# GpSimd builds half of the second weight, in a head of the program put in another order

## What was changed

The first half batch's encoding moves from the masking rounds into the first weight's turning. The second tile's first layer goes to a bank of its own (psB). The second half batch is encoded in two slots of the second weight's turning and during the second tile's second layer, which now stands in the head. VectorE builds row blocks 0 to 3 of the second weight, GpSimd 4 to 7. GpSimd's exponential for the S4D factors waits until the second tile's second layer is done, and the token groups come later. Four mask and weight blocks are loaded ahead of the parameters, and six masks can be in flight instead of three. `exp`, `ts` and `tt` (GpSimd), `build`, `encode`, `low`, `finish` and `z_low` are as before.

```diff
+    LEAD = 4
+    HEAD_SLOTS = (10, 13)
...
+        MB = 6
+        mk = [w2[1][:, 2 * n:2 * n + 2, :].rearrange("p a b -> p (a b)").bitcast(I32) for n in range(4)] + \
+             [s32[1][:, :, :].rearrange("p a b -> p (a b)").bitcast(I32),
+              z_parts[:, :, :].rearrange("p a b -> p (a b)").bitcast(I32)]
         tok_heads = tok[:, :, :, :].rearrange("p b c (a h) -> p (b c) a h", a=2)
         x_nat = U[0:H2, :, :, :].rearrange("p a b c -> p (a b c)")
         ai_nat = Yb[0:H2, 0, :, :, :].rearrange("p a b c -> p (a b c)")
...
         def group_of(g, j):
-            if isinstance(g, int) and g >= NB - 1:
-                return NB - 1 if (g, j) == (NB - 1, 1) else None
-            return g if j == 3 else None
+            if not isinstance(g, int):
+                return g - 1 if j == 3 else None
+            return {(NB - 2, 1): NB - 3, (NB - 2, 3): NB - 2, (NB - 1, 1): NB - 1}.get((g, j))
         def whole(eng, tile):
-            for j in range(TILES):
...
                 after(pe, mask_read, r - 1)
                 pe.matmul(psA[:, r % 2, 0:32], blocks[:, :], mred[:, r % 2, :], start=True, stop=True)\
                     .then_inc(mask_spread, 1)
-                if r == 0:
+                if r == LEAD:
                     turn_parameters()
-                if r < KT - 1:
-                    gather(0, r + 1, 0)
             pe.wait_ge(mask_read, KT)
             pe.wait_ge(w1_squared, KT)
             pe.matmul(psA[:, 0, 0:KT], ones[:, :], squares[:, 0, :], start=True, stop=True).then_inc(sum_spread, 1)
             pe.wait_ge(centred, KT)
-            pe.wait_ge(mask_read, KT)
...
+            def encoded_product(h, k):
+                if h == 0:
+                    pe.wait_ge(hi_ready, k + 1)
+                    pe.wait_ge(lo_ready, k + 1)
+                product1(0, h, k, psA)
+            def next_gather(m):
+                if m < KT - 1:
+                    gather(0, m + 1, 0)
+            turn_weights(0, lambda r: w1_nat[:, r, :], lambda m: None, next_gather, encoded_product)
+            for h in range(2):
+                layer1(0, 1, 1, h, psB)
+            spread_sum(1, sq8[:, :], psT)
+            def before_w2(m):
+                if m == 0:
+                    pe.wait_ge(w2_built, 4)
+                if m == KT:
+                    pe.wait_ge(w2_rest_built, 4)
+                if m == 2:
+                    pe.wait_ge(h1_ready, 4)
+            def second_gather(m):
+                if m in HEAD_SLOTS:
+                    gather(1, HEAD_SLOTS.index(m), 1)
+            pe.wait_ge(w_scaled[1], 1)
+            pe.wait_ge(z_turned, 32)
+            turn_weights(1, w2_nat, before_w2, second_gather, lambda h, k: product2(h, k, (z_hi, z_lo)))
+            rest = KT - len(HEAD_SLOTS)
+            for h in range(2):
+                layer2(1, h, z_last, lambda k: gather(1, len(HEAD_SLOTS) + rest * h // 2 + k // 2, 1)
+                       if k % 2 == 0 and k // 2 < rest // 2 else None)
...
-                elif m == 8:
-                    ortho_square(0)
-                elif m == 11:
-                    std(0, 0, 0)
-                elif m == 13:
-                    ortho_square(1)
+                if m < KT - 1:
+                    gathered(m + 1)
+                if m < KT:
+                    high(m, 0, m, scanned, m)
+                if m in (4, 7, 11, 13):
+                    ortho_square((4, 7, 11, 13).index(m))
                 weights_high_part(0, w1, m)
-            for r in range(2, 6):
+            rows_high(0, 0, 0, 0, 0)
+            ortho_square(4)
+            std(0, 0, 0, spare)
+            rows_high(0, 0, 1, 1, 1)
+            ortho_square(5)
+            std(1, 0, 0, spare)
+            std(0, 1, 1, spare)
+            normalised(0, 0)
+            for r in range(6, KT):
                 ortho_square(r)
+            act.wait_ge(base_ready, 1)
+            act.activation(zr, tmp[0], ACT.Sin)
+            act.activation(zi, tmp[0], ACT.Sin, scale=0.5).then_inc(sines, 1)
+            std(1, 1, 1, spare)
+            act.wait_ge(w_scaled[1], 1)
+            for m in range(2 * KT):
+                weights_high_part(1, w2, m)
+                if m == 2:
+                    normalised(1, 1)
+                if m in HEAD_SLOTS:
+                    gathered(KT + HEAD_SLOTS.index(m))
+                if m - 1 in HEAD_SLOTS:
+                    d = HEAD_SLOTS.index(m - 1)
+                    high(KT + d, 1, d, scanned, KT + d)
+            for d in range(len(HEAD_SLOTS), KT):
+                gathered(KT + d)
+                high(KT + d, 1, d, scanned, KT + d)
             def tile(g, j):
                 i, q, kind = TILES * g + j, 2 * g + j // 2, makes(g, j)
...
-                    if s == 0:
-                        dve.wait_ge(mask_spread, r + 1)
-                        after(dve, masked, r - 1)
-                        dve.tensor_scalar(bmask[:, r % 2, :], psA[:, r % 2, 0:32], 0.0, None, ALU.is_gt)\
-                            .then_inc(mask_read, 1)
-                    elif r < KT - 1:
-                        mask_sum(r + 1)
-                return step
+            mask_sum(1)
             for r in range(KT):
-                encode(0, r, 0, None, between_encoding(r))
+                dve.wait_ge(mask_spread, r + 1)
+                after(dve, masked, r - 1)
+                dve.tensor_scalar(bmask[:, r % 2, :], psA[:, r % 2, 0:32], 0.0, None, ALU.is_gt)\
+                    .then_inc(mask_read, 1)
+                if r < KT - 2:
+                    mask_sum(r + 2)
                 dve.wait_ge(mask_read, r + 1)
                 dve.wait_ge(ld_w[r], 16)
                 wr = w1_nat[:, r, :].rearrange("p (b w) -> p b w", w=32)
...
                                          in1=bmask[:, r % 2, :].unsqueeze(2).to_broadcast([P, 32, 32]),
                                          op0=ALU.mult, op1=ALU.mult, accum_out=sums[:, r:r + 1])\
                     .then_inc(masked, 1)
-                low(r, 0, r)
                 dve.wait_ge(masked, r + 1)
                 dve.tensor_scalar(nmean[:, r:r + 1], sums[:, r:r + 1], -1.0 / D, None, ALU.mult)\
                     .then_inc(mean_ready, 1)
+            encode(0, 0, 0, None)
...
-                if m == 3:
-                    one_hot(1, 1)
-                    dve.wait_ge(ld_sc, 16)
-                    dve.tensor_scalar(sc28[:, :], sc[:, :], 2.0 ** -28, None, ALU.mult).then_inc(nibbles, 1)
-                elif m == 5:
-                    dve.wait_ge(ld_pk, 16)
-                    dve.tensor_scalar(w2hi_i, w2hi_i, 0x88, None, ALU.bitwise_xor).then_inc(nibbles, 1)
-                elif m == 7:
-                    rows_low(0, 0, 0)
-                elif m == 9:
-                    statistics(0, 0)
-                elif m == 13:
-                    normalise(0, 0, rowcoef[:, 0:1])
-                    residual(0, 0, 0)
-            def between_w2(slot_in, slot_out):
-                def step(m):
...
+            def second_encode(d):
+                encode(1, d, 1, None)
+            def between_w2(m):
+                if m == 7:
+                    z_low(1)
+                elif m == 13:
+                    finish(0, 0, 0)
+                if m - 1 in HEAD_SLOTS:
+                    second_encode(HEAD_SLOTS.index(m - 1))
+                elif m - 2 in HEAD_SLOTS:
+                    d = HEAD_SLOTS.index(m - 2)
+                    low(KT + d, 1, d)
+            weights_low(0, w1, between)
+            flip_nibbles()
+            rows_low(0, 0, 0)
+            statistics(0, 0)
+            low_nibbles()
+            normalise(0, 0, rowcoef[:, 0:1])
+            residual(0, 0, 0)
+            residual(0, 0, 1)
+            statistics(1, 0)
+            rows_low(1, 1, 1)
+            statistics(0, 1)
+            high_nibbles()
+            normalise(1, 0, None)
+            build(0)
+            build(1)
+            normalise(0, 1, rowcoef[:, 1:2])
+            residual(1, 1, 0)
+            residual(1, 1, 1)
+            statistics(1, 1)
+            z_low(0)
+            build(2)
+            dve.wait_ge(w2_squared, KT)
+            link(dve.tensor_scalar(sq8[:, :], sc[:, :], 8.0, None, ALU.mult))
+            link(dve.tensor_tensor(sq8[:, :], sq8[:, :], sq8[:, :], ALU.mult))
+            dve.tensor_tensor(sq8[:, :], sq8[:, :], squares[:, 1, :], ALU.add).then_inc(cols_ready, 1)
+            build(3)
+            weight_scale(1)
+            normalise(1, 1, None)
+            dve.wait_ge(base_ready, 1)
+            dve.reciprocal(norm[:, :], norm[:, :]).then_inc(norm_ready, 1)
+            weights_low(1, w2, between_w2)
+            for d in range(len(HEAD_SLOTS), KT):
+                second_encode(d)
+                if d == 3:
+                    finish(0, 0, 1)
+                low(KT + d, 1, d)
+            one_hot(2, 0)
             def tile(g, j):
                 i, q, kind = TILES * g + j, 2 * g + j // 2, makes(g, j)
                 text, par = text_batch(g), (j // 2 + 1) % 2
...
```

(99 more changed lines are left out.)

146 lines of the change are left out of this document (47 added, 99 removed).

## The computation

```python
h = s4d_kernel(log_dt, x, B, inv_A_real, A_imag, 1024)               # (8, 128, 1024)
h = concat([h, decay_average(encode_trigrams(codebook, x_txt))], 1)  # (8, 640, 1024)
w1 = weight * block_mask
h = h + einsum('bsk,nk->bsn', layernorm(h), w1)
w2 = (nibbles(base_packed) - 8.0) * scales + w_ortho
h = h + einsum('bsi,oi->bso', layernorm(h), w2)
```

## Baseline

| what | before |
|---|---|
| median of 3 runs | 1034.31 us (1033.8 to 1036.01) |
| the profiled execution's own time | 1032.88 us |
| its span | 1031.2 us |
| PE busy | 947.7 us (92%) |
| DVE busy | 693.9 us (67%) |
| ACT busy | 455.6 us (44%) |
| POOL busy | 373.4 us (36%) |

### Profiler output for the unedited kernel

How to read it: one execution, slowest core, us unless ns; L and a number is a source line. 1 busy time by engine, 2 the same in 40 slices (tenths; PEclk the granted TensorE clock), 3 DMA queues, 4 the chain that set the end, 5 groups by cost and what they waited for, 6 DMA issues and landing times.

```text
span 1031.2 us, 14744 instructions
## 1 busy us (share of the span) xinstructions
PE 947.7 (92%) x4658; PEld 466.2 (45%) x4658; DVE 693.9 (67%) x1549; ACT 455.6 (44%) x780; POOL 373.4 (36%) x492
## 2 busy tenths in 40 slices
PE   3393589999999999999999999999999999999998
PEld 2151344544544454445445444544545444444443
DVE  6979978676677668676766776586768454444432
ACT  3783453434444444444444444444434455354321
POOL 3899689750192048007401910570084000000000
PEclk9997599999999999999999999999999999999999
DMA  8750122223222333332222224233222233322512
GB/s 270 257 148 13 28 66 63 67 62 67 62 67 61 77 69 88 73 74 66 61 66 61 66 61 94 58 82 87 61 61 62 62 79 90 78 62 62 123 42 62
DMA packets 184548, 81.39 MB, mean 79 GB/s; under 512 B 171840, under 2 KB 175040, under 8 KB 184512
## 3 DMA queue, kind: packets, MB, share of 16 engines
q1 hardware_dynamic: 184512, 80.94, 32.2%
HBM read 18.00 MB, written 20.97 MB: 38 GB/s over the span
## 4 chain that ended last, share of the span: by engine, by line
PE 47%; DVE 21%; ACT 10%; issue 8%; POOL 6%; DMA 4%; SPq 2%; DVEq 0%; ACTq 0%; POOLq 0%
PE psB L418 8%; PE psB L420 8%; PE psB L419 8%; PE psA L402 6%; PE psA L404 6%; PE psA L403 6%; DVE s L819 4%; DMA h_rows_lo<-s_lo 3%; DVE hrow L965 3%; PE psT L437 3%; ACT z L610 3%; DVE prod L811 2%; DVE s_lo L826 2%; DVE prod L807 2%; SPq L276 1%
## 5 line engine op out<-in xcount | busy, mean ns | idle before, releaser
L402 PE MATMUL psA<-w_hi,s_hi 128*128 128x512 f16 x640 | 243.6, 381 | 1.9 <-DVE w_lo L789 1.8
L404 PE MATMUL psA<-w_hi,s_lo 128*128 128x512 f16 x640 | 243.2, 380 | 0.0
L403 PE MATMUL psA<-w_lo,s_hi 128*128 128x512 f16 x640 | 243.2, 380 | 0.0
L418 PE MATMUL psB<-w_hi,z_hi 128*128 128x512 f16 x624 | 237.7, 381 | 3.7 <-DVE w_lo L789 3.7
L419 PE MATMUL psB<-w_lo,z_hi 128*128 128x512 f16 x624 | 237.7, 381 | 0.0
L420 PE MATMUL psB<-w_hi,z_lo 128*128 128x512 f16 x624 | 237.7, 381 | 0.0
L580 ACT ACTIVATE s_hi<-s 128x256 f16<-128x256 f32 x160 | 66.3, 414 | 236.5 <-DVE s L819 235.1
L610 ACT ACTIVATE z<-hrow,row_mean 128x1024 f32<-128x1024 f32 x80 | 91.9, 1148 | 137.6 <-DVE row_mean L946 69.5
L1284 POOL TENSOR_TENSOR zg<-zp,ones 128x80 f32<-128x80 f32 x16 | 6.1, 384 | 352.9 <-PE psT L437 352.8
L953 DVE SCALAR_TENSOR_TENSOR hrow<-psB,ws,hrow 128x512 f32<-128x512 f32 x80 | 59.7, 746 | 84.0 <-PE psB L420 83.8
L826 DVE TENSOR_TENSOR s_lo<-s,s_hi 128x256 f16<-128x256 f32 x160 | 85.3, 537 | 29.4 <-ACT s_hi L580 29.4
(11 more groups left out here) (207 smaller groups left out, 1335.4 us busy)
## 6 DMA issues: line engine op xcount, KB each, us to landing
out<-hrow SPq DMA_DIRECT2D x39, 512.0 KB, 3.1
tok<-in_L_attn_weight SPq DMA_DIRECT2D x8, 512.0 KB, 6.6
tok<-in_L_ffn_w_ortho SPq DMA_DIRECT2D x6, 512.0 KB, 4.2
w_hi<-in_L_ffn_base_packed SPq DMA_DIRECT2D x1, 2048.0 KB, 10.7
s<-in_L_attn_mask SPq DMA_DIRECT2D x3, 512.0 KB, 7.6
z_parts<-in_L_attn_mask SPq DMA_DIRECT2D x3, 512.0 KB, 6.2
idx<-in_x_txt SPq DMA_DIRECT2D x8, 129.0 KB, 3.3
idx<-in_x_txt SPq DMA_DIRECT2D x8, 128.0 KB, 3.2
```

Of the source, the lines that this page charges most:

```text
L402: pe.matmul(psA[:, h, :], hi, wh, start=(k == 0), stop=False)
L403: pe.matmul(psA[:, h, :], hi, wl, start=False, stop=False)
L404: mm = pe.matmul(psA[:, h, :], lo, wh, start=False, stop=(k == KT - 1))
L418: pe.matmul(psB[:, h, :], z_cols[0][:, k, :], wh, start=(k == 0), stop=False)
```

## A guess before measuring

The prediction took TensorE's waiting for VectorE in the head as the bound: second layer done at 151 us, plus 3, less 2, gave 152 against 155. It forecast 1031 us, 8 in 10 between 1018 and 1041.

## On the chip

Run time went up by 1.0%.

The kernel takes 1045.28 us (median of 4 runs, 1043.68 to 1048.24) where it took 1034.14 us before: a ratio of 1.0103, 95% interval 1.0086 to 1.0119. It is slower by 11.1 us. The profiled execution is the longest of the four, 1048.24 us, with a span of 1046.5 us, so its waits add up to somewhat more than the median shows. The median counts the profiled run, the ratio only the three timed ones; between kernels the two differ by up to 1.6 us, so where it matters both are given.

The account below looks back on a forecast made before the run.

Parts of the forecast that it names:

- Nothing behind the head: After the head: GpSimd's exponential is pushed later, but the first token group comes four tiles later, so no wait was expected.
- 152 against 155: End of the head: the work through the second tile's second layer counted as done at 152 us, against 155 before.
- losses of 3, less 2: Third tile may lose 3 us, lacking its own second layer to cover normalising; 2 us allowed back for overstated bubbles.
- 6 to 8 us leave VectorE: Second weight: four blocks at up to 1.90 + 1.20 us each move from VectorE to GpSimd, sparing VectorE 6 to 8 us.

## Looking back

### Why the prediction was wrong

**The main cause.** Of the 11.1 us, about 6.6 come from blocks of TensorE's instructions that arrive while DMAs turn the encoded text into rows (transposing DMAs). The change takes one batch more out of the loop, since the token groups come later. While the loop runs, no instruction block moves; out of the loop TensorE's program arrives in 16 KB blocks. One batch sooner than before, they fall 2.6 to 3.3 us behind the last encoded slice in three tiles of batches 6 and 7, while the transposes of its rows are under way. The transposes then land in about 5.1 and 4.7 us instead of 3.3 and 3.2, ScalarE gets the rows some 1.4 us later, and TensorE waits 2.3 us in each of the three tiles (6.9 us together, 1.7 before). Behind the third wait its granted clock is low for about 3.5 us, an estimated 1.7 us more. Putting 120 idle instructions into TensorE's program, where it waits anyway, moved the blocks: the waits fell to 1.7 us and the kernel from 1045.3 to 1038.7 us, with the rest of the change in place. In the two profiled executions, which lie further apart (15.3 us), 7.1 us come in this late stretch and the rest is there by the twenty-fourth tile.

The Trainium skill, "Runtime: NRT & Kernel Launch", section "Instruction fetch mechanics", says that instructions are refilled in 16 KiB blocks of 256 by the engine's sequencer over its own DMA queue, and that crossing into the next block is mostly hidden. The trace agrees on the size and the count (16 KB per 242 to 265 instructions) and on TensorE itself, which waits here for VectorE and not for instructions; the cost shows in another transfer, as the 1.5 to 1.8 us by which the transposes land later: in this, the measurement decides, and the crossing is not free.

**"Nothing behind the head" was the step that cost most.** The prediction counted to 155 us and took the remaining 880 us over from before. It asked only whether token groups would be waited for. They were not, as it said; but that they come later was bought by unrolling one more batch, and that has a price the sum had no term for.

**"152 against 155" was the step that failed in the head.** The prediction took TensorE's finished work as the measure: second layer done at 151 us plus losses of 3, less 2. That layer was in fact done at 147.6 us, sooner than forecast. But TensorE then ran out of work: the 3 us of loss in the third tile were 8.0 us of idle time between 156 and 182 us (1.1 before), from 150 to 300 us it was idle for 12.8 us where it had been for 3.2, and in a wait of 6.26 us up to 171.5 us its granted clock fell to 0.5 (1.2 of 2.4 GHz), where it stayed until 177.6 us. What counted was the third tile's rows, at the end of VectorE's and ScalarE's chain, and they came at 154.7 instead of 149.9 us. In the change and five variants of its head, all with the instruction blocks as they fall, the time goes with these rows: rows at 154.7, 152.4, 151.9, 150.4, 149.5 and 147.4 us, kernels of 1045.3, 1044.6, 1043.8, 1042.4, 1041.0 and 1039.0 us. With the second layer put back into the third tile TensorE's waits moved before 156 us and the time stayed (1044.6 us): the lead was in the wrong engine.

**Part of that delay is a load order.** The forecast had the first weight's turning end at 77 us with encoding steps of about 3 us. The steps were shorter, 2.6 us, but the turning began at 45.6 us and not at 42, after a wait of 5.42 us for a mask block, and went on to 79.5 us (the last low half), because ScalarE waited 4.74 us for a block of `ffn_w_ortho`. Its load stood in the queue behind a transpose that needs the last encoded slice, and that slice is now done at 66.9 us. With the load issued first the third tile's rows were where they had been before (149.5 us) and the kernel took 1041.0 us, 4.3 us less by the medians and 2.7 by the ratios. Up to some 2 us of that may lie behind the head, where its late waits were 4.9 us and not 6.9. Whether the rest adds up with the gain from shifted instruction blocks to the whole 11.1 us was not tried.

**GpSimd's blocks were priced well and valued badly.** Four operations of about 1.5 us per block, 24 us in all, were forecast, and 26 us measured (1.3 to 1.7 us each), up to 119 us where 115 was forecast; TensorE waited 0.85 us for them. But "6 to 8 us leave VectorE" was read from blocks that took 1.90 + 1.20 us, beside a busy GpSimd. With GpSimd idle a block takes VectorE 0.74 + 0.75 us. VectorE's four blocks beside GpSimd took 9.3 us together, and all eight alone 11.9 us: sharing spared it 2.6 us. With all eight on VectorE the kernel took 1042.4 us, no more than with GpSimd's help. The Trainium skill, "SBUF — State Buffer", section "SBUF: two separate sides", has VectorE and GpSimd share a port pair that one of them locks for a whole instruction, while the other blocks; the 1.78 us for an operation that takes 0.74 alone agrees with that, the trace does not show the lock.

**What held:** the second weight's turning began at 109 us (forecast 106; 108.8 before); the last six encoding steps took 2.57 us (about 3); no token group was waited for.

**What stays open.** Mending the head in three places (VectorE builds all blocks, encoding steps overlapped, the load first) gave 1039.0 us, 6.3 us less by the medians and 6.7 by the ratios. Alone they gave 2.9, 1.5 and 4.3 by the medians (8.7 together) and 1.4, 1.5 and 2.7 by the ratios (5.6), so whether they add up cannot be said. In that kernel the late waits are as in the change, 6.9 us where before had 1.7; that 5.2 us more is about its distance from before (4.7 us). Why one block holds the transposes up is not shown; the trace has only the gap, 1.5 us with at most 10 GB/s behind the block. Blocks that fall among transposes in earlier tiles were not taken apart.

### What to carry to other kernels

When a change moves iterations out of a loop, look at the instruction queue in the DMA view, before and after, and at which transfers the blocks fall among: the cost can lie hundreds of us from the edit, in code that is unchanged. Count a head by the moment when the slowest chain delivers what the steady part needs, not by how much of TensorE's work is done. And price an operation that is to move off an engine by its length with its neighbour idle; beside a busy neighbour the same operation looks twice as dear as it is.

### What was not expected of the hardware

- One 16 KB block of instructions, against 0.40 MB of other traffic in the same 5 us, went with transposes of 5.1 and 4.7 us instead of 3.3 and 3.2; without it, in the same tile, they were back at 3.3 and 3.2. Where the block came 2.0 us behind the last encoded slice and not 2.6, TensorE's wait was 0.42 us and not 2.28.
- The loop's 375 us from 290 to 665 us saw no instruction block; the 185 us behind it saw seven of TensorE's.
- An operation of VectorE with two inputs (int32 and float32, 128x512) took 0.74 us with GpSimd idle and up to 1.78 us beside it.
